# Attention pipeline with scores three units ahead, shifts split on GpSimd, and a new order within a step

## The edit

The scores are issued three units ahead of the unit in work, where it was two. `shift_halves` moves from VectorE to GpSimd; there it is three instructions (scale to fp32, copy to fp16, subtract) where VectorE had two. The shifts of the first half of a batch are transposed into the bank of the query transposes (PQ) and those of the second half stay in PX, with other waits. `normalise` multiplies all 32 heads in one instruction, into a buffer AO with another order of its axes; GpSimd's addition becomes two instructions and comes one step later. Within a step, the shift transposes move from units 1 and 5 to 0 and 4, their copies from 2 and 6 to 1 and 5, the query transposes' first half from 2 to 0, `queries_back` from 3 to 4, `normalise` from 4 to 6, ScalarE's copy of the sums from 2 to 3, its copy of transposed queries from 3 to 1, and VectorE's one from unit 0 of the next step to 7.

```diff
         QT = [sb(f"QT{i}", [128, JP, G * 128], fp16) for i in range(3)]
         NM = [sb(f"NM{i}", [128, 2, 2, 2, G], fp32) for i in range(2)]
         MP = sb("MP", [128, 2, 2, 2, G], fp16)
+        MS = [sb(f"MS{i}", [128, 2, 2, G], fp32) for i in range(2)]
         MT = [sb(f"MT{i}", [32, 128], fp16) for i in range(2)]
         P = [sb(f"P{i}", [128, KVH, G * 128], fp32) for i in range(2)]
         OS = [sb(f"OS{i}", [128, G * 128], fp32) for i in range(2)]
         RC = [sb(f"RC{i}", [128, G, 4, 2], fp32) for i in range(2)]
-        AO = [sb(f"AO{i}", [128, 2, 4, G, D], fp32) for i in range(2)]
+        AO = [sb(f"AO{i}", [128, G, 4, 2, D], fp32) for i in range(2)]
         ST1 = sb("ST1", [128, B, 6], fp32)
         MV1 = sb("MV1", [128, B, 2], fp32)
         VE1 = sb("VE1", [128, B], fp32)
...
             def add_attention(b):
 
                 pool.wait_ge(ao_ready, b + 1)
-                nc.gpsimd.tensor_tensor(X[:, b, :], X[:, b, :], AO[b % 2][:, :, :, :, :].rearrange(
-                    "p s c g d -> p (s c g d)"), ALU.add).then_inc(x1_ready, 1)
+                for s in range(2):
+                    xs = X[:, b, s * 128:s * 128 + 128].rearrange("p (c g d) -> p c g d", c=4, g=G)
+                    last = nc.gpsimd.tensor_tensor(xs, xs, AO[b % 2][:, :, :, s, :].rearrange("p g c d -> p c g d"),
+                                                   ALU.add)
+                last.then_inc(x1_ready, 1)
+
+            def shift_halves(b, hf):
+
+                pool.wait_ge(max_done, NC * b + 4 * hf + 4)
+                if b or hf:
+                    pool.wait_ge(mtr_done, 2 * b + hf)
+                scaled = MS[hf][:, :, :, :].rearrange("p s a g -> p s (a g)")
+                high = MP[:, :, 0, :, :].rearrange("p s a g -> p s (a g)")
+                nc.gpsimd.tensor_scalar(scaled, NM[b % 2][:, hf, :, :, :].rearrange("p s a g -> p s (a g)"), 1.0 / SHIFT,
+                                        None, ALU.mult).then_inc(ms_ready, 1)
+                pool.wait_ge(ms_ready, 2 * b + hf + 1)
+                nc.gpsimd.tensor_copy(high, scaled).then_inc(mh_ready, 1)
+                pool.wait_ge(mh_ready, 2 * b + hf + 1)
+                nc.gpsimd.tensor_tensor(MP[:, :, 1, :, :].rearrange("p s a g -> p s (a g)"), scaled, high,
+                                        ALU.subtract).then_inc(mp_ready, 1)
 
             inverse_roots(0)
             for r in range(2):
...
             nc.gpsimd.memset(va[1][:, :, :, 17 + D:32], 0.0).then_inc(v_ready, 1)
 
             for t in range(-1, B + 1):
+                if has(t, 0):
+                    shift_halves(t, 1)
                 if t in (0, 2, 5):
                     inverse_roots({0: 2, 2: 3, 5: 4}[t])
-                if has(t, -1):
-                    add_attention(t - 1)
+                if has(t, -2):
+                    add_attention(t - 2)
                 if has(t, 3):
                     layer_norm(t + 3, 1 if t + 3 < GB else (t + 3) // GB + 1)
                     high_queries(t + 3)
+                if has(t, 1):
+                    shift_halves(t + 1, 0)
+                if has(t, 3):
                     pool.wait_ge(hi_ready, halves_of(t + 3))
                     low_queries(t + 3, slice(0, QH))
                 if t == B - 2:
                     pool.wait_ge(ve2_ready, 1)
                     nc.gpsimd.tensor_tensor(RS2[:, :], VE2[:, :], HALF[:, 0:GB], ALU.pow).then_inc(rs2_ready, 1)
 
+            add_attention(B - 1)
             for n in range(1, NG):
                 pool.wait_ge(ve2_ready, n + 1)
                 nc.gpsimd.tensor_tensor(RS2[:, :], VE2[:, :], HALF[:, 0:GB], ALU.pow).then_inc(rs2_ready, 1)
...
                             act.wait_ge(pv_done, 2 * (t - 2) + c // 4 + 1)
                         nc.scalar.activation(P[t % 2][:, c, :], PT_[c % 2][:, :], ACT.Exp,
                                              scale=SCALE).then_inc(exp_done, 1)
-                    if c == 2 and has(t, -1):
+                    if c == 3 and has(t, -1):
                         act.wait_ge(pv_done, 2 * t)
                         nc.scalar.copy(OS[(t - 1) % 2][:, :], PO[:, :]).then_inc(os_ready, 1)
-                    if c == 3 and has(t, 2):
+                    if c == 1 and has(t, 2):
                         stacked_out(t + 2)
                     if t == -1:
                         if c == 0:
...
                             keys_out(c - 3)
                     if t in (0, 1) and c in (1, 6):
                         sign(0, 2 * t + c // 6)
-                    if t == 1 and c == 5:
+                    if t == 1 and c == 3:
                         keys_out(6)
                     if t in (2, 3) and c in (1, 6):
                         sign(1, 2 * (t - 2) + c // 6)
...
                 nc.vector.tensor_reduce(NM[b % 2][:, c // 4, c % 2, c // 2 % 2, :], PS_[u % 3][:, :].rearrange(
                     "p (g t) -> p g t", g=G), AX.X, ALU.max, negate=True).then_inc(max_done, 1)
 
-            def shift_halves(b, hf):
-
-                dve.wait_ge(max_done, NC * b + 4 * hf + 4)
-                if b or hf:
-                    dve.wait_ge(mtr_done, 2 * b + hf)
-                nc.vector.tensor_scalar(MP[:, :, 0, :, :].rearrange("p s a g -> p s (a g)"),
-                                        NM[b % 2][:, hf, :, :, :].rearrange("p s a g -> p s (a g)"), 1.0 / SHIFT, None,
-                                        ALU.mult).then_inc(mh_ready, 1)
-                dve.wait_ge(mh_ready, 2 * b + hf + 1)
-                nc.vector.scalar_tensor_tensor(MP[:, :, 1, :, :].rearrange("p s a g -> p s (a g)"),
-                                               NM[b % 2][:, hf, :, :, :].rearrange("p s a g -> p s (a g)"), 1.0 / SHIFT,
-                                               MP[:, :, 0, :, :].rearrange("p s a g -> p s (a g)"), ALU.mult,
-                                               ALU.subtract).then_inc(mp_ready, 1)
-
             def shift_out(b, hf):
                 dve.wait_ge(mtr_done, 2 * b + hf + 1)
                 if b:
                     dve.wait_ge(m_ld[hf], 16 * b)
-                nc.vector.tensor_copy(MT[hf][:, :], PXh[0:32, 0:128]).then_inc(mt_ready, 1)
+                nc.vector.tensor_copy(MT[hf][:, :], (PQh, PXh)[hf][0:32, 0:128]).then_inc(mt_ready, 1)
 
             def stacked_out(b):
 
...
                 dve.wait_ge(rc_ready, b + 1)
                 if b >= 2:
                     dve.wait_ge(x1_ready, b)
-                for s in range(2):
-                    last = nc.vector.tensor_tensor(
-                        AO[b % 2][:, s, :, :, :].rearrange("p c g d -> p g c d"), by_head[:, :, :, s, 0:D],
-                        RC[b % 2][:, :, :, s:s + 1].to_broadcast([128, G, 4, D]),
-                        ALU.mult)
-                last.then_inc(ao_ready, 1)
+                nc.vector.tensor_tensor(
+                    AO[b % 2][:, :, :, :, :].rearrange("p g c s d -> p (g c s) d"),
+                    PX[:, :].rearrange("p (h r) -> p h r", r=16)[:, :, 0:D],
+                    RC[b % 2][:, :, :, :].rearrange("p g c (s o) -> p (g c s) o", o=1).to_broadcast([128, QH, D]),
+                    ALU.mult).then_inc(ao_ready, 1)
 
             statistics(0, 0)
             aggregates(0)
...
                 for c in range(NC):
                     if has(t, 1):
                         maxima(t + 1, c)
-                    if c == 0 and has(t, 1) and t >= 0:
-                        stacked_out(t + 1)
-                    if c == 2 and has(t, 0):
+                    if c == 1 and has(t, 0):
                         shift_out(t, 1)
-                    if c == 3 and has(t, 1):
-                        shift_halves(t + 1, 0)
-                    if c == 4 and has(t, -1):
+                    if c == 5 and has(t, 1):
+                        shift_out(t + 1, 0)
+                    if c == 6 and has(t, -1):
                         normalise(t - 1)
-                    if c == 6 and has(t, 1):
-                        shift_out(t + 1, 0)
-                    if c == 7 and has(t, 1):
-                        shift_halves(t + 1, 1)
+                    if c == 7 and has(t, 2):
+                        stacked_out(t + 2)
                     if t == -1:
                         if c == 0:
                             largest_of_all()
...
                             aggregates(2)
                     if t == 0 and c == 0:
                         offsets(2)
-                    if t in (0, 2) and c == 5:
+                    if t in (0, 2) and c == 3:
                         keys_out(5 + t)
                     if t in (1, 4) and c < GB:
                         statistics(STAT[3 + (t == 4)].start + c, 3 + (t == 4))
...
 
             def shift_back(b, hf):
                 pe.wait_ge(mp_ready, 2 * b + hf + 1)
-                if b or hf:
-                    pe.wait_ge(mt_ready, 2 * b + hf)
-                if hf == 0 and b >= 2:
-                    pe.wait_ge(ao_ready, b - 1)
```

(56 more changed lines are left out.)

## The computation

```python
def attention(q, k, v):                       # QH = 32 heads of D = 8, KVH = 8, G = QH // KVH = 4
    qh = q.reshape(b, s, KVH, G, D).transpose(0, 2, 3, 1, 4)
    kh = k.reshape(b, s, KVH, D).transpose(0, 2, 1, 3)
    vh = v.reshape(b, s, KVH, D).transpose(0, 2, 1, 3)
    scores = jnp.einsum('bkgsd,bktd->bkgst', qh, kh) * scale
    attn = jax.nn.softmax(scores, axis=-1)
    out = jnp.einsum('bkgst,bktd->bkgsd', attn, vh)
    return out.transpose(0, 3, 1, 2, 4).reshape(b, s, E)

def ffn(x, up_weight, down_weight, up_scale, down_scale, output_scale):
    hidden = jax.nn.relu(jnp.einsum('bsd,hd->bsh', x, sign(up_weight)) * up_scale)      # 1024 hidden
    return jnp.einsum('bsh,dh->bsd', hidden, sign(down_weight)) * down_scale * output_scale

x = x + jnp.tanh(g_xattn[0]) * attention(layernorm(x), ctx_512, ctx_512)
x = x + jnp.tanh(g_ffn[0]) * ffn(layernorm(x), ...)
```

## Where the time went without the edit

| What | Value |
|---|---|
| Time, median of 3 runs | 241.63 us |
| Profiled execution, its own time | 241.86 us |
| Span of the profiled execution | 240.1 us |
| TensorE matmul (PE) busy | 210.6 us (88%) |
| VectorE (DVE) busy | 200.2 us (83%) |
| ScalarE (ACT) busy | 153.1 us (64%) |
| GpSimd (POOL) busy | 76.4 us (32%) |
| Chain that ended last, by engine | PE 42%, DVE 33%, ACT 10%, issue 6%, DMA 5% |

### One profiled run, no edit

How to read it: one execution, slowest core, us unless ns; L and a number is a source line. 1 busy time by engine, 2 the same in 40 slices (tenths; PEclk the granted TensorE clock), 3 DMA queues, 4 the chain that set the end, 5 groups by cost and what they waited for, 6 DMA issues and landing times.

```text
span 240.1 us, 4917 instructions
## 1 busy us (share of the span) xinstructions
PE 210.6 (88%) x1809; PEld 114.6 (48%) x1809; DVE 200.2 (83%) x488; ACT 153.1 (64%) x255; POOL 76.4 (32%) x96
## 2 busy tenths in 40 slices
PE   5659899798997999999989899889999999899992
PEld 4436444343442534443544444325366567466561
DVE  7669968989899598889889888999487986968635
ACT  1674737776883557766675776647678476683870
POOL 2495700824527055346436634120140020020000
PEclk9755759999999599999999999989999999999998
DMA  4991000000000000000000000000000200200202
GB/s 117 285 365 46 4 1 4 1 5 1 5 1 4 4 1 3 4 3 4 3 5 1 5 3 5 1 3 5 0 0 3 68 22 0 87 3 1 89 3 87
DMA packets 10616, 7.54 MB, mean 31 GB/s; under 512 B 5088, under 2 KB 10336, under 8 KB 10592
## 3 DMA queue, kind: packets, MB, share of 16 engines
q1 hardware_dynamic: 8832, 6.95, 9.2%
q10 hardware_dynamic: 1760, 0.27, 0.8%
HBM read 4.86 MB, written 2.10 MB: 29 GB/s over the span
## 4 chain that ended last, share of the span: by engine, by line
PE 42%; DVE 33%; ACT 10%; issue 6%; DMA 5%; ACTq 2%; POOL 1%; DVEq 0%
DVE NM L564 11%; PE PO L801 8%; PE PS L773 6%; PE PT L787 6%; PE PS L867 6%; DMA QT<-MT 5%; PE PX L809 4%; ACT P L394 4%; PE PT L953 4%; DVE HP L558 3%; ACT OS L398 2%; DVE YS L720 2%; DVE AO L605 2%; DVE RC L600 2%; DVE ST L524 2%
## 5 line engine op out<-in xcount | busy, mean ns | idle before, releaser
L394 ACT ACTIVATE P<-PT 128x512 f32<-128x512 f32 x128 | 73.7, 600 | 48.1 <-PE PT L787 47.3
L564 DVE TENSOR_REDUCE NM<-PS 128x4 f32<-128x512 f32 x128 | 84.6, 677 | 1.0 <-PE PS L773 1.0
L773 PE MATMUL PS<-KTA,QT 64*128 64x128 bf16 x512 | 45.3, 232 | 6.5 <-DVE NM L564 4.1
L787 PE MATMUL PT<-QT,KTA 64*128 64x512 f16 x128 | 45.6, 399 | 3.0 <-ACT P L394 1.4
L773 PEld LDWEIGHTS PS<-KTA,QT 64*128 64x128 f16 x512 | 26.6, 99 | 44.0 <-issue 29.6
L255 POOL TENSOR_TENSOR X<-X,AO 128x256 f32<-128x256 f32 x16 | 12.1, 756 | 90.4 <-DVE AO L605 90.4
L801 PE MATMUL PO<-P,VA 128*32 128x512 f32 x256 | 36.8, 642 | 0.0
L558 DVE TENSOR_TENSOR HP<-HF,HP 128x512 f16<-128x512 f32 x32 | 22.0, 689 | 14.3 <-ACT HP L368 14.2
L359 ACT ACTIVATE HF<-PS,UN 128x512 f32<-128x512 f32 x32 | 22.1, 689 | 18.0 <-PE PS L867 16.6
L867 PE MATMUL PS<-XT,UT 128*128 128x512 f16 x128 | 31.9, 379 | 0.5 <-DVE XT L554 0.5
L227 POOL TENSOR_TENSOR QS<-Q,QS 128x768 f16<-128x768 f32 (+1 forms) x17 | 26.7, 1574 | 6.0 <-ACT QS L342 4.8
(11 more groups left out here) (108 smaller groups left out, 267.0 us busy)
## 6 DMA issues: line engine op xcount, KB each, us to landing
out<-X SPq DMA_DIRECT2D x16, 128.0 KB, 1.7
X<-in_x SPq DMA_DIRECT2D x3, 512.0 KB, 8.9
UW<-in_L_ffn_up_weight SPq DMA_DIRECT2D x1, 1024.0 KB, 9.3
DW<-in_L_ffn_down_weight SPq DMA_DIRECT2D x1, 1024.0 KB, 10.3
QT<-MT SPq DMA_DIRECT2D x32, 8.0 KB
X<-in_x SPq DMA_DIRECT2D x1, 384.0 KB, 4.8
CTX<-in_ctx SPq DMA_DIRECT2D x1, 384.0 KB, 7.5
X<-in_x ACTq DMA_DIRECT2D x1, 128.0 KB, 2.6
```

The source lines that it names most:

```text
L394: nc.scalar.activation(P[t % 2][:, c, :], PT_[c % 2][:, :], ACT.Exp, scale=SCALE).then_inc(exp_done, 1)
L564: nc.vector.tensor_reduce(NM[b % 2][:, c // 4, c % 2, c // 2 % 2, :], PS_[u % 3][:, :].rearrange("p (g t) -> p g t", g=G), AX.X, ALU.max, ...
L773: last = nc.tensor.matmul(PS_[u % 3][:, g * 128:(g + 1) * 128], QT[b % 3][rows, c // 2, g * 128:(g + 1) * 128], KTA[rows, b, c // 2 * 128: ...
L787: nc.tensor.matmul(PT_[c % 2][:, :], KTA[rows, b, c // 2 * 128:c // 2 * 128 + 128], QT[b % 3][rows, c // 2, :], start=True, stop=True).the ...
```

## A guess before measuring

VectorE was taken to bound early attention steps, a loop of waits the late ones, then TensorE. Savings of 1.4 + 4.8 + 0.5 less 1 us gave 5.7 us net, so 236.0 us, 8 times in 10 between 231.0 and 241.0.

## Measured

New time over old: 1.0243, so slower.

The changed kernel takes 247.51 us (246.71 to 248.46, 4 runs) against 241.64 us before (241.53 to 241.89), a ratio of 1.0243 with a 95% interval of 1.0197 to 1.0289: 5.9 us slower, where about 5.7 us less was forecast. In what follows, ratios and their intervals leave out executions that came out over 1.5% above the fastest of the same kernel, while medians and ranges in us hold all of them.

What follows compares the result with a forecast made beforehand.

Steps and rivals of the forecast that it cites:

- The old loop was cut: Six steps from 99.02 to 149.30 us, 8.38 us each: shift transposes stop waiting for their own step's products; transfers get more time.
- Late steps bound by TensorE at 8.15 us: Six steps from 99.02 to 149.30 us: TensorE's 7.79 us busy plus leftover waiting sets each, saving 6 x 0.23 = 1.4 us.
- Early steps 0.8 us shorter each: Six steps from 40.84 to 99.02 us, VectorE the limit: less shift work there saves 6 x 0.8 = 4.8 us.
- GpSimd's hand-overs and a late first shift, 1 us: Attention pipeline: GpSimd's long queue at the start delays the first shift and its hand-overs are slower, together costing about 1 us.
- The rival I named: Shifts on GpSimd make TensorE wait at both shift transposes every step, giving about 244.5 us; chance of slower 0.11.

## Looking back

### Why the prediction was wrong

**The main cause.** Among many moves, the change puts VectorE's copy of the second half of the stacked queries at the end of unit 7, ahead of the next batch's first maxima, while TensorE makes those transposes only in unit 6. VectorE takes its instructions in order: it waits for the transposes (16.1 us idle in all, 0.7 before the change), copies for 0.69 us and takes the maxima for another 0.69 us, and TensorE, whose scores need the bank that these maxima free, waits 1.05 us a step (20.7 us over the run until maxima, 4.1 before). With the copy alone put back behind the maxima, the changed kernel took 236.99 us, 0.9726 times the kernel before, where with it at unit 7 the ratio is 1.0243, and the late step fell from 8.87 to 7.82 us. With the copy alone moved to unit 7, the kernel before became 1.0484 times as long and its late step 8.97 us for 8.38; there VectorE did not wait for the transposes in the late steps, and the 0.68 us of the copy ahead of the maxima were enough. The Trainium skill, in PSUM — Partial Sum Buffer, section "Engine vs sequencer instructions", says that VectorE's queue is strictly first in, first out; the 0.80 us of standstill ahead of the copy, with maxima due behind it, agrees.

**The old loop was cut (right).** Before the change one loop of waits set the late steps: TensorE's sums, their copy, VectorE's products, the transpose of the shifts and their 1.68 us transfer. The forecast said that it would open. It did: the transfer, 5% of the chain before, is absent from the chain after. What was left out is that the new order makes a ring of its own, a closed chain of waits round all engines that is gone through once a step. I checked where each piece of the shifts had gone, and not what each moved instruction waits for and what stands behind it.

**Late steps bound by TensorE at 8.15 us (wrong as run, and mis-sized).** The forecast took 8.38 us down to 8.15 for each of the six late steps, from TensorE's 7.79 us busy plus small leftover waits. They took 8.87 us. The step that failed is the assumption that waits left over would be small: one in-order copy gave 1.05 us a step. With that copy put back they took 7.82 us, so the term itself was too cautious too: I took TensorE's 7.79 us busy per step as a floor, but in the changed kernel TensorE is busy 42.27 us in the stretch of 53.18 us that holds its late steps, 7.05 us a step, at a granted clock of 1.00 as before. So the recorded busy time of the same matmuls depends on the order of the work, and the profile's busy TensorE was no floor.

**Early steps 0.8 us shorter each (wrong).** The forecast took the six early steps before the change as alike, 9.70 us each with VectorE as their limit. By the starts of ScalarE's copies of the sums they took 10.09, 9.92, 8.41, 11.42, 9.97 and 8.37 us: the third and the last were already as short as late steps, and in the fifth VectorE was busy only 7.38 of 9.97 us while TensorE ran at a lower clock. The third and the fifth in the trace before (the columns are the stretch, its length, the busy us of TensorE, its weight loads, VectorE, ScalarE and GpSimd, the granted clock, DMA share and GB/s):

```profile
60.21:68.62 8.41, 7.83 (x80) 3.67 (x80) 7.80 (x20) 6.33 (x12) 4.09 (x5) 1.00 0.02 4
...
80.04:90.01 9.97, 9.68 (x84) 4.55 (x82) 7.38 (x20) 5.93 (x11) 4.08 (x5) 0.77 0.01 2
```

So a relief of VectorE could give much in three of the six at most. Together they took 59.08 us after the change for 58.18 before, and 55.18 us with the copy put back, 0.5 us less each than before. The second of them, at a granted clock of 1.00 in all three kernels, took 9.92 us before, 9.78 changed and 8.80 with the copy put back; the third took 8.41, 8.86 and 8.17. The relief is real where VectorE was the limit, and the new ring ate most of it.

**GpSimd's hand-overs and a late first shift, 1 us (wrong in sign and place).** GpSimd's three small operations for the shifts of half a batch run from 97.26 to 98.08 us, 0.82 us, not over 2 us, and TensorE's transposes of shifts waited 0.7 us in all for them. The first shifts were transposed at 20.38 us where it was 22.16 before. Still 4.0 us were lost up to step 1, that is, before ScalarE first copies sums out. Two waits of VectorE show there, 2.46 us before a copy of keys and 2.52 us before the stacked queries at unit 7. Putting the copy back returned 2.0 of the 4.0 us; the other 2 were not tried, and their cause stays open. The keys' copy, moved to unit 3 while ScalarE's copy of the queries ahead of the keys stays on TensorE's path (1.19 us waited), is my guess. The clock may have a part too: eight transposes near 27.5 us took 1.03 us in the changed kernel and 0.62 us in the kernel before.

**The rival I named (wrong).** Slow shifts on GpSimd, behind its long query operations, were to give the slow outcome. With the shifts back on VectorE the changed kernel took 249.18 us (ratio 1.0178) and its late step stayed at 8.87 us. The change did come out slower, but by the engine that I had called relieved.

**What else is on the ring.** ScalarE's copy of the sums, moved one unit later and just ahead of the transposes back, costs 0.42 us a step: put back alone, the step is 8.45 us and the ratio to the kernel before 1.0003. With scores two units ahead and all else changed, the step is 8.47 us and TensorE's idle time before the scores 5.9 us for 22.7, so the longer lead, meant as slack, is what ties TensorE to the maxima behind the copy. In the order before the change the early copy costs 0.59 us a step even with two units of lead (8.97 us for 8.38), by way of a VectorE that also carries the shifts.

### What to carry to other kernels

When an instruction moves on an in-order engine, look at two things: how long ago its input was made there, and who waits for what stands behind it; an instruction that waits 0.80 us can cost another engine 1.05 us a step though its own engine is only three quarters busy. A freed engine and a cut loop say only that the old ring is gone: follow the new order once round all engines before its gain is added up. Two waits that follow each other on one ring don't hide each other: either piece put back alone shortened the step (by 1.05 and by 0.42 us), so a piece that is not the main cause can still win time. And before a mean over several steps goes into a forecast, look at each of them: six steps of 9.70 us in the mean were two of 8.4 us and four of 9.9 to 11.4 us.

### What the runs showed of the hardware that was not expected

A tiny VectorE operation can take as long as a GpSimd operation beside it. In the timeline of the kernel before, the shifts' scaling of 16 numbers a partition, at best 174 ns, lasted as long as GpSimd's subtraction did:

```profile
45.06 1.64 POOL L227 TENSOR_TENSOR QS<-Q,QS 128x768 f16<-128x768 f32 x1
45.18 1.54 DVE L572 TENSOR_SCALAR MP<-NM 128x16 f16<-128x16 f32 x1
...
46.76 0.18 DVE L576 SCALAR_TENSOR_TENSOR MP<-NM,MP 128x16 f16<-128x16 f32 x1
```

Its mean over 32 is 438 ns, so 32 x 0.264 = 8.4 us of VectorE's time lay above the best case, which the move to GpSimd ended. The Trainium skill, in SBUF — State Buffer, section "Who interferes with whom", says that VectorE's tensor_scalar can need a pair of ports that it shares with GpSimd, held for a whole instruction; the row that ends within 0.02 us of GpSimd's agrees.

TensorE's granted clock does not explain the loss in the late steps: it is 1.00 there in both kernels, and eight transposes take 0.62 us in either. Its mean over the run, 0.986 in the profile of the changed kernel and 0.925 in that of the kernel before, must not be compared. The profile of the changed kernel says 1.00 up to 44 us, but eight transposes took 1.03 us at 37.10 us and 0.62 us at 40.09 us:

```profile
37.10 1.03 PE L763 MATMUL PQ<-IDH,QS 128*128 128x128 f16 x8
40.09 0.62 PE L763 MATMUL PQ<-IDH,QS 128*128 128x128 f16 x8
```

In the kernel before, eight of them took 1.04 us at 22.91 us, where the granted clock is recorded as 0.50. So the recorded clock can read 1.00 while the matmuls run at the pace of the lower level; the durations of like instructions show it.
